# A WKV + 32-expert kernel: first pair's low part by PE and ACT, context scaled first, statistics and scans of pairs three and four moved

## The chip, the cores and the metric

The kernel runs on one core of one Trainium2 chip. The metric is device microseconds (us) of one execution, lower is better. Engines are called PE (TensorE), DVE (VectorE), ACT (ScalarE), POOL (GpSimd) and SP (SyncE, which only starts transfers here). They run their own instruction lists side by side and meet only at semaphores.

## The reference, cut to what matters

```python
# x, ctx: (16, 128, 256); WKV over the 128 tokens of each of 16 batches, 256 channels
x = x + tanh(g_xattn) * wkv(time_decay, time_first, k=layernorm(x), v=ctx)
#   wkv:  state = exp(-exp(decay)) * state + exp(k_t) * [v_t, 1];
#         y_t = (state_v + exp(u + k_t) v_t) / (state_1 + exp(u + k_t))
x = x + tanh(g_ffn) * moe(layernorm(x))
#   moe:  logits = h @ gate_w.T; softmax, top 8 of 32, those under 0.05 dropped, renormalised
#         out = sum over 32 experts e of  c_e * ((silu(h @ Wg_e.T) * (h @ Wu_e.T)) @ Wd_e.T)
#         hidden 256, expert width 96
```

## The kernel before, in words

Tokens are laid out as 8 **pairs** of batches (pair 0 is "pair one" of the title, 256 tokens each) and 4 **groups** of two pairs (512 tokens). The experts' 32 x 96 inner columns are cut into 24 **slices** of 128; a group's slice is a **unit**, so the work is 96 units. All products are made in fp16 with three terms (high x high, low x high, high x low), so everything that PE multiplies exists twice: `xn_hi`/`xn_lo` for the tokens, `w_hi`/`w_lo` for the weights, `h_hi`/`h_lo` for the hidden values.

A pair's **front half**: layernorm statistics, `act_norm1` (ACT), transposes `pe_keys` (PE), `act_exp` (ACT, writes `F`), `act_ctx` (ACT multiplies the context by tanh of the gate), `dve_values` (F times context), two scans `dve_scan`, `dve_sums`, two `dve_inverse`, `dve_mix`, `dve_residual` (adds to `xT`, increments `x2_ready`). The **back half**: `pe_natural` (transpose), statistics, POOL's power -0.5, `act_norm2`, `pe_normalised` (transpose), `act_x_high` (ACT writes `xn_hi`), `dve_x_low` (DVE subtracts, writes `xn_lo`).

A weight slice is loaded into one of four slots of `w_stage`, cast by ACT (`weight_high`), and its low part made by POOL (slices of `POOL_LOWS`, which ACT scales in place first), by PE and ACT (`PE_LOWS` 2, 3, 4: PE forms 64 w - w_hi in PSUM with fp32 and fp16 products, `pe_weight_low`, and ACT copies it out) or by DVE (the others). A slot is loaded again only when its low part is made.

The order is written out by hand per engine. After a head, each engine runs a loop over steps m from -8 to 95. In a full step PE does `gate(m+6)`, `up(m+6)`, `down(m)`; ACT does `act_silu(m+6)` and `act_high`; DVE does `dve_prod(m+6)` (silu times up), `dve_low(m+1)` (h_lo) and `dve_h(m+3)` (times the expert's weight of each token). `down(n)` waits for `dve_low(n)`, `gate(d)` for `act_silu(d-2)`, `up(d)` for `dve_prod(d-3)`. The first four slices' products are cut in two token halves and belong to the head and the negative steps; `m = 2` is the first full step (`prod(8)`). The steps of the pairs' front and back halves are put into this loop by `pair_at(m, two, even, odd)`: `base(g) = 24 g - 30`, so for pair 2 it is m = two - 6, for pair 3 m = odd - 6. The routing of group 0 (`dve_route_logits`, `_weights`, `_spread`, `act_route_exp`) stands just ahead of the loop. `ACT_TABLE_LOAD` is put in wherever ACT changes between Exp and Silu.

`Chain.link` makes an engine wait until its own instruction has ended; without it the engine's queue goes on to the next instruction while one executes. `sem_inc` in `dve_inverse` is such a queue instruction: it lets POOL start the low part of a weight slice (`sums_ready`). The DVE work of pair 2's front half and the low parts of slices 8 to 23 lie in steps -6 to 13.

## Time and profile before

| | us |
|---|---|
| median of 3 runs (range) | 427.93 (427.75 to 427.94) |
| the profiled execution, whole | 428.1 |
| its span, first to last instruction | 426.3 |
| PE busy, x2102 matmuls | 409.3 (96%) |
| DVE busy | 305.2 (72%) |
| ACT busy | 213.2 (50%) |
| POOL busy | 38.8 (9%) |

The span is cut by the work into a head (to 26.8 us: loads, first pair's front half, first weights), the first pairs' products in halves (to 50 us), the change to full units (to 61 us), and the steady loop. A row of a timeline has start, duration, engine, line, operation, tiles and shapes, and in brackets how long the engine was idle before it and what ended that. PEclk is the clock granted to PE, 1.00 for 2.4 GHz and 0.50 for 1.2 GHz.

### The profile page before, as it was taken

The numbers are of one execution on the slowest core, as the hardware profiler recorded it, in microseconds if no ns is written. First come the engines' busy times: TensorE is split into PE (matmuls) and PEld (weight loads), VectorE is DVE, ScalarE is ACT, GpSimd is POOL, SyncE is SP. The second block draws the span as 40 slices with busy tenths as digits, with TensorE's granted clock in tenths as the row PEclk, the third lists the DMA queues.
The fourth block names the chain that finished last, engine by engine and source line by source line (L and its number), as shares of the span: only waits on it lengthen the run. The fifth ranks groups of instructions, "written<-read, shape, count | busy, mean of one in ns | idle before, by whom it ended". The sixth has DMA issues, their size and how long they took to land.

```text
span 426.3 us, 5743 instructions
## 1 busy us (share of the span) xinstructions
PE 409.3 (96%) x2102; PEld 204.6 (48%) x2102; DVE 305.2 (72%) x539; ACT 213.2 (50%) x412; POOL 38.8 (9%) x60
## 2 busy tenths in 40 slices
PE   5979959999999999999999999999999999999996
PEld 3658824444454444444445445444444444444442
DVE  4986888999866897778656898679647555544555
ACT  5778787477559245445459344442244332233232
POOL 3343023033200000101100000100100000000000
PEclk9789989999999999999999999999999999999999
DMA  7937021227000010000000010000000010000001
GB/s 242 291 124 237 36 75 44 100 80 238 24 0 2 0 49 2 0 2 0 0 2 0 2 49 2 1 0 2 0 2 0 2 49 0 2 0 2 0 1 49
DMA packets 11452, 18.23 MB, mean 43 GB/s; under 512 B 1184, under 2 KB 7328, under 8 KB 11424
## 3 DMA queue, kind: packets, MB, share of 16 engines
q1 hardware_dynamic: 11136, 17.83, 12.8%
q8 instruction: 16, 0.26, 0.2%
q14 instruction: 12, 0.10, 0.1%
q10 hardware_dynamic: 288, 0.04, 0.1%
HBM read 15.77 MB, written 2.10 MB: 42 GB/s over the span
## 4 chain that ended last, share of the span: by engine, by line
PE 93%; ACT 2%; DVE 2%; issue 1%; DMA 1%; POOL 0%; DVEq 0%; ACTq 0%
PE ps_gate L852 29%; PE ps_up L852 29%; PE ps_acc L929 28%; PE ps_gate L831 1%; PE ps_h L796 1%; DMA x_nat<-in_x 1%; ACT xn L343 1%; PE ps_h L804 1%; PE ps_gate L843 1%; PE ps_h L784 1%; DVE G L586 1%; PE ps_h L814 1%; DVE h_lo L504 0%; PE ps_h L824 0%; PE ps_acc L784 0%
## 5 line engine op out<-in xcount | busy, mean ns | idle before, releaser
L384 ACT ACTIVATE hidden<-ps_gate 128x512 f32<-128x512 f32 x96 | 57.3, 596 | 179.4 <-PE ps_gate L852 179.1
L656 DVE TENSOR_TENSOR hidden<-hidden,ps_up 128x512 f32<-128x512 f32 x96 | 65.7, 686 | 101.4 <-PE ps_up L852 86.9
L852 PE MATMUL ps_gate<-xn_hi,w_hi 128*128 128x512 f16 (+1 forms) x204 | 75.0, 368 | 0.0
L852 PE MATMUL ps_gate<-xn_lo,w_hi 128*128 128x512 f16 (+1 forms) x204 | 75.0, 368 | 0.0
L852 PE MATMUL ps_gate<-xn_hi,w_lo 128*128 128x512 f16 (+1 forms) x204 | 75.0, 368 | 0.0
L852 PE MATMUL ps_up<-xn_hi,w_hi 128*128 128x512 f16 (+1 forms) x204 | 74.6, 366 | 0.0
L852 PE MATMUL ps_up<-xn_lo,w_hi 128*128 128x512 f16 (+1 forms) x204 | 74.5, 365 | 0.0
L852 PE MATMUL ps_up<-xn_hi,w_lo 128*128 128x512 f16 (+1 forms) x204 | 74.3, 364 | 0.0
L929 PE MATMUL ps_acc<-h_hi,w_hi 128*128 128x512 f16 x192 | 72.8, 379 | 1.4 <-DVE h_lo L504 1.4
L929 PE MATMUL ps_acc<-h_lo,w_hi 128*128 128x512 f16 x192 | 72.8, 379 | 0.0
L929 PE MATMUL ps_acc<-h_hi,w_lo 128*128 128x512 f16 x192 | 72.8, 379 | 0.0
L504 DVE TENSOR_TENSOR h_lo<-hidden,h_hi 128x512 f16<-128x512 f32 x96 | 67.8, 706 | 0.2
L663 DVE TENSOR_TENSOR hidden<-hidden,comb 128x512 f32<-128x512 f32 x96 | 65.9, 687 | 1.2
L391 ACT CAST h_hi<-hidden 128x512 f16<-128x512 f32 x96 | 58.5, 610 | 7.4 <-DVE hidden L663 7.4
L929 PEld LDWEIGHTS ps_acc<-h_hi,w_hi 128*128 128x128 f16 x192 | 18.8, 98 | 25.6 <-DVE h_lo L504 3.6
L852 PEld LDWEIGHTS ps_gate<-xn_hi,w_lo 128*128 128x128 f16 x204 | 20.1, 99 | 21.5 <-issue 0.6
L852 PEld LDWEIGHTS ps_up<-xn_hi,w_hi 128*128 128x128 f16 x204 | 20.0, 98 | 21.4 <-issue 0.5
L852 PEld LDWEIGHTS ps_up<-xn_hi,w_lo 128*128 128x128 f16 x204 | 20.0, 98 | 21.2 <-issue 0.3
L852 PEld LDWEIGHTS ps_up<-xn_lo,w_hi 128*128 128x128 f16 x204 | 20.0, 98 | 21.2 <-issue 0.3
L929 PEld LDWEIGHTS ps_acc<-h_hi,w_lo 128*128 128x128 f16 x192 | 18.8, 98 | 22.7
L929 PEld LDWEIGHTS ps_acc<-h_lo,w_hi 128*128 128x128 f16 x192 | 18.8, 98 | 22.0
L852 PEld LDWEIGHTS ps_gate<-xn_lo,w_hi 128*128 128x128 f16 x204 | 20.2, 99 | 18.9 <-issue 0.3
...
## 6 DMA issues: line engine op xcount, KB each, us to landing
...
par<-in_params ACTq DMA_DIRECT2D x1, 4.0 KB, 2.4
```

Source lines behind the costliest of these rows:

```text
L343: last = nc.scalar.activation(xn1[:, p % 2, i, :], x_nat[:, p % XRING, i, :], ACT.Identity, bias=nm1[:, p, i, :], scale=rs1[:, p, i, :])
L384: nc.scalar.activation(hidden_of(d), bank_of(ps_gate[:, d % 2, :], d), ACT.Silu, scale=GU_UNSCALE).then_inc(silu_ready, 1)
L391: nc.scalar.copy(h_hi[:, n % SRING, :], hidden[:, n % HRING, :]).then_inc(hh_ready, 1)
L504: nc.vector.tensor_tensor(h_lo[:, n % SRING, :], hidden[:, n % HRING, :], h_hi[:, n % SRING, :], ALU.subtract).then_inc(hl_ready, 1)
L586: ch.link(nc.vector.tensor_tensor_scan(flat(G[:, kh]), flat(lam[:, kh]), flat(F[:, p % 2, kh]), 0.0, ALU.mult, ALU.add))
L656: nc.vector.tensor_tensor(h, h, bank_of(ps_up[:, d % 3, :], d), ALU.mult).then_inc(prod_ready, 1)
L663: nc.vector.tensor_tensor(h, h, comb[:, n // NJ % 2, :], ALU.mult).then_inc(h_ready, 1)
L784: last = nc.tensor.transpose(keys[:, kh, i, :], xn1[:, p % 2, i, kh * P:(kh + 1) * P], ident[:])
L796: last = nc.tensor.transpose(nat[:, i, kh * P:(kh + 1) * P], xT[:, kh, at:at + T], ident[:])
L804: last = nc.tensor.transpose(xnT[:, kh, i, :], xn2[:, p % 2, i, kh * P:(kh + 1) * P], ident[:])
L852: last = nc.tensor.matmul(acc, w[:, n % NJ, col], xx[:, kh, tok], start=(kh == 0 and i == 0), stop=(kh == KH - 1 and i == 2))
L929: last = nc.tensor.matmul(ps_acc[:, m, :], w[:, j, col], h[:, n % SRING, :], start=(j == 0 and i == 0), stop=(j == NJ - 1 and i == 2), ski ...
```

## The change

Seven edits, none of which alters the result's definition:

1. `act_ctx(act, 0)` stands ahead of `act_exp(act, 0)`; tanh stands ahead of the exponentials of the parameters.
2. Weight slices are cast in the order 0, 2, 1, 3 (`HIGHS`), and `gate_hi` after the low parts of 2 and 3.
3. Pair 0's `xn_lo`: instead of `dve_x_low(0)`, PE forms xn2^T - xn_hi in a PSUM bank (`pe_first_x_diff`: four fp32 products with the identity, two fp16 ones with its negative) and ACT copies it to fp16 (`act_first_x_low`).
4. Warming products on PE: 28 and 24 become 26, 8, 20 and 12, in other places, into another bank.
5. Statistics of pair 2 go from ACT to DVE (`dve_stats1(2)` in the head). Pair 3's are split: sums in the head, squares at m = -6, POOL's part at m = -6, `act_norm1(3)` from m = 1 to m = -4.
6. DVE head: `x_low(1)` ahead of `weight_low(8)`, `route_logits` ahead of `prod(3)`; both `dve_h` of units 0 and 1 ahead of `prod(6)`.
7. Pair 2's first scan goes from m = -3 to -6, its second from -1 to 2, sums 1 to 2, inverses 2 and 3 to 3 and 4, mix and residual 4 to 5, with POOL's slices 11 and 12; the scans and sums of pairs 3, 5 and 7 go one step later.

```diff
+HIGHS = (0, 2, 1) + tuple(range(3, NJ))
...
+        def act_first_x_low(act):
+            act.wait_ge(xd_ready, 1)
+            nc.scalar.copy(xn_lo[:, :, tokens(0)], ps_up[:, 2, :].rearrange("p (k t) -> p k t", k=KH)).then_inc(xl_ready, 1)
...
             act_norm1(act, 0)
+            act_ctx(act, 0)
             act.wait_ge(u_ready, 2)
             act_exp(act, 0)
-            act_ctx(act, 0)
...
                 if m == -6:
                     act_ctx(act, 2)
+                    act_squares1(ch, 3)
                 if m == -4:
                     act_comb(act, 0)
-                if m == -1:
-                    act_stats1(act, ch, 3)
-                if m == 1:
                     act_norm1(act, 3)
...
-            dve_x_low(dve, 0)
...
-            dve_prod(dve, 2)
+            dve_stats1(dve, ch, 2)
...
-                if (p := pair_at(m, 3, 3, 11)) is not None:
+                if (p := pair_at(m, 0, 3, 12)) is not None:
                     dve_scan(dve, ch, p, 0)
-                if (p := pair_at(m, 5, 4, 12)) is not None:
+                if (p := pair_at(m, 8, 4, 13)) is not None:
                     dve_scan(dve, ch, p, 1)
-                if (p := pair_at(m, 7, 5, 13)) is not None:
+                if (p := pair_at(m, 8, 5, 14)) is not None:
                     dve_sums(dve, ch, p, 0)
                     dve_sums(dve, ch, p, 1)
-                if (p := pair_at(m, 8, 6, 15)) is not None:
+                if (p := pair_at(m, 9, 6, 15)) is not None:
                     dve_inverse(dve, ch, 0)
-                if (p := pair_at(m, 9, 7, 16)) is not None:
+                if (p := pair_at(m, 10, 7, 16)) is not None:
                     dve_inverse(dve, ch, 1)
-                if (p := pair_at(m, 10, 8, 17)) is not None:
+                if (p := pair_at(m, 11, 8, 17)) is not None:
                     dve_mix(dve, ch)
                     dve_residual(dve, p)
...
+        def pe_first_x_diff(pe):
+            pe.wait_ge(xn2_ready, 1)
+            diff = ps_up[:, 2, :]
+            for i in range(PAIR):
+                for kh in range(KH):
+                    nc.tensor.matmul(diff[:, kh * PTOK + i * T:kh * PTOK + (i + 1) * T],
+                                     xn2[:, 0, i, kh * P:(kh + 1) * P], ident[:], start=(i == 0 and kh == 0), stop=False,
+                                     skip_group_check=True)
+            pe.wait_ge(xh_ready, 1)
+            for kh in range(KH):
+                last = nc.tensor.matmul(diff[:, kh * PTOK:(kh + 1) * PTOK], minus[:], xn_hi[:, kh, tokens(0)],
+                                        start=False, stop=(kh == KH - 1), skip_group_check=True)
+            last.then_inc(xd_ready, 1)
...
             pe_weight_low(pe, 4)
+            pe_warm(pe, 12)
             pe_normalised(pe, 0)
             pe.wait_ge(wl_act, len(PE_LOWS))
+            pe_first_x_diff(pe)
             first_high(pe, 0)
```

**PE, end of the head**, before (the 843 and 844 rows are the low part of slice 4, 804 the transposes of pair 0's normalised tokens, 860 the first products of pair 0):

```order
L796 MATMUL ps_up<-ident,xT 128x128 x4
L843 MATMUL ps_gate<-w_stage,wide 128x512
L844 MATMUL ps_gate<-w_hi,minus 128x512
L843 MATMUL ps_gate<-w_stage,wide 128x256
L844 MATMUL ps_gate<-w_hi,minus 128x256
L804 MATMUL ps_up<-ident,xn 128x128 x4
L860 MATMUL ps_gate<-xn_hi,w_hi 128x256
```

and in the changed kernel:

```order
L812 MATMUL ps_up<-ident,xT 128x128 x4
L874 MATMUL ps_gate<-w_stage,wide 128x512
L875 MATMUL ps_gate<-w_hi,minus 128x512
L874 MATMUL ps_gate<-w_stage,wide 128x256
L875 MATMUL ps_gate<-w_hi,minus 128x256
L862 MATMUL ps_acc<-ident 128x256 x12
L835 MATMUL ps_up<-ident,xn 128x128 x4
L821 MATMUL ps_up<-ident,xn 128x128 x4
L826 MATMUL ps_up<-xn_hi,minus 128x256 x2
L891 MATMUL ps_gate<-xn_hi,w_hi 128x256
```

Twelve warming products and the six of the difference now stand ahead of the first products.

**DVE, from the two products after the routing to `prod(8)`**, before (656 is `prod`, 578 `values`, 663 `h`, 504 `low`, 586 a scan, 649 the low part of a weight slice, 591 `sums`):

```order
L656 TENSOR_TENSOR hidden<-hidden,ps_up 128x2x256
L663 TENSOR_TENSOR hidden<-hidden,comb 128x512 x2
L504 TENSOR_TENSOR h_lo<-hidden,h_hi 128x512
L586 SCALAR_TENSOR_TENSOR G<-lam,F 128x516
L656 TENSOR_TENSOR hidden<-hidden,ps_up 128x2x256
L504 TENSOR_TENSOR h_lo<-hidden,h_hi 128x512
L586 SCALAR_TENSOR_TENSOR G<-lam,F 128x516
L663 TENSOR_TENSOR hidden<-hidden,comb 128x512
L649 SCALAR_TENSOR_TENSOR w_lo<-w_stage,w_hi 128x768
```

and in the changed kernel, same place:

```order
L593 TENSOR_TENSOR F<-F,ctxT 128x2x2x128
L601 SCALAR_TENSOR_TENSOR G<-lam,F 128x516
L678 TENSOR_TENSOR hidden<-hidden,comb 128x512 x2
L671 TENSOR_TENSOR hidden<-hidden,ps_up 128x2x256
L519 TENSOR_TENSOR h_lo<-hidden,h_hi 128x512
L671 TENSOR_TENSOR hidden<-hidden,ps_up 128x2x256
L519 TENSOR_TENSOR h_lo<-hidden,h_hi 128x512
L678 TENSOR_TENSOR hidden<-hidden,comb 128x512
L664 SCALAR_TENSOR_TENSOR w_lo<-w_stage,w_hi 128x768
```

The first scan now stands ahead of `prod(6)`, the second is gone from here; it and the sums stand after `prod(8)` and `low(3)`:

```order
L671 TENSOR_TENSOR hidden<-hidden,ps_up 128x512
L519 TENSOR_TENSOR h_lo<-hidden,h_hi 128x512
L601 SCALAR_TENSOR_TENSOR G<-lam,F 128x516
L606 SCALAR_TENSOR_TENSOR G<-G,c_in,F 128x4x128 x2
L678 TENSOR_TENSOR hidden<-hidden,comb 128x512
```

**ACT, ahead of the first full `silu`**, before (391 is `act_high`, 317 `act_ctx(3)`, 303 and 305 weight casts, 343 `act_norm1(3)`, 353 `act_exp(3)`, 384 `silu`):

```order
L391 CAST h_hi<-hidden 128x512
L317 ACTIVATE ctxT<-ctxT,tg 128x2x256
L303 ACTIVATE w_hi<-w_stage 128x768
L343 ACTIVATE xn<-x_nat,nm,rs 128x256 x2
L303 ACTIVATE w_hi<-w_stage 128x768
L305 ACTIVATE w_stage<-w_stage 128x768
L353 ACT_TABLE_LOAD
L353 ACTIVATE F<-ps_h,u_low 128x2x128 x2
L384 ACT_TABLE_LOAD
L384 ACTIVATE hidden<-ps_gate 128x512
```

and in the changed kernel, from a little earlier:

```order
L391 ACTIVATE comb<-ps_h 128x512
L352 ACTIVATE xn<-x_nat,nm,rs 128x256 x2
L404 CAST h_hi<-hidden 128x512
L397 ACTIVATE hidden<-ps_gate 128x2x256
L404 CAST h_hi<-hidden 128x512 x2
L319 ACTIVATE ctxT<-ctxT,tg 128x2x256
L305 ACTIVATE w_hi<-w_stage 128x768 x2
L307 ACTIVATE w_stage<-w_stage 128x768
L362 ACT_TABLE_LOAD
```

`act_norm1(3)` went from between the weight casts to a place ahead of the first `act_high`.

## Rows read from the trace of the kernel before

**Rows 1.** Busy time by stretch: us, PE, PEld, DVE, ACT, POOL busy (instructions), PEclk, DMA share, GB/s

```profile
50.00:61.00 11.00, 6.37 (x43) 3.87 (x41) 10.52 (x14) 7.38 (x19) 2.52 (x3) 0.99 0.12 36
61.00:423.00 362.00, 361.82 (x1769) 169.12 (x1767) 257.27 (x435) 168.50 (x323) 20.25 (x31) 1.00 0.06 20
```

**Rows 2.** Waits of PE from 26 to 62 us: total, times, longest

```profile
PE ps_h L784 <- ACT xn L343: 3.4, 1, 3.4
```

**Rows 3.** Busy time by stretch again, cut where the granted clock changes

```profile
6.20:9.60 3.40, 1.49 (x12) 0.91 (x9) 1.69 (x11) 2.55 (x6) 1.06 (x2) 1.00 0.95 307
9.60:16.40 6.80, 5.78 (x27) 4.32 (x28) 6.46 (x7) 5.59 (x10) 1.65 (x2) 0.50 1.06 369
26.70:30.10 3.40, 3.28 (x16) 2.39 (x17) 3.11 (x3) 2.73 (x3) 1.84 (x2) 0.50 0.03 8
54.00:57.40 3.40, 1.97 (x9) 0.51 (x7) 3.33 (x6) 1.41 (x7) 1.77 (x2) 1.00 0.00 0
```

**Rows 4.** Timeline of DVE, ACT and PE in the head

```profile
9.62 0.43 DVE L578 TENSOR_TENSOR F<-F,ctxT 128x256 f32<-128x256 f32 x1 [1.63 <-ACT ctxT L317]
...
24.30 1.03 ACT L362 ACTIVATE xn<-ps_up,nm,rs 128x256 f32<-128x256 f32 x2
...
21.64 1.13 PE L843 MATMUL ps_gate<-w_stage,wide 128*128 128x512 f32 x2 [1.06 <-ACT w_hi L303]
...
23.25 0.27 PE L844 MATMUL ps_gate<-w_hi,minus 128*128 128x256 f16 x1
...
26.82 0.37 PE L860 MATMUL ps_gate<-xn_hi,w_hi 128*128 128x256 f16 x1 [0.77 <-ACT xn_hi L368]
```

**Rows 5.** Line 843, fp32 products of the weights' low parts: ns min/median/max

```profile
L843 PEld LDWEIGHTS ps_gate<-w_stage,wide x8: 186/190/201, 16.4 to 22.8; 128*128 128x128 f32 x8
```

**Rows 6.** Timeline of DVE, routing to the first full product

```profile
43.29 0.47 DVE L624 MAX8 e<-E 128x8 f32<-128x32 f32 x4 [0.38 <-ACT E L372]
...
50.30 0.69 DVE L656 TENSOR_TENSOR hidden<-hidden,ps_up 128x512 f32<-128x512 f32 x1 [1.11 <-PE ps_up L852]
...
55.36 1.23 DVE L586 TENSOR_TENSOR_SCAN G<-lam,F 128x516 f32<-128x516 f32 x1
56.62 0.69 DVE L663 TENSOR_TENSOR hidden<-hidden,comb 128x512 f32<-128x512 f32 x1
...
60.23 1.53 DVE L591 SCALAR_TENSOR_TENSOR G<-G,c_in,F 128x512 f32<-128x512 f32 x2
...
65.86 0.69 DVE L656 TENSOR_TENSOR hidden<-hidden,ps_up 128x512 f32<-128x512 f32 x1 [3.38 <-ACT hidden L384]
```

**Rows 7.** Timeline of ACT, ahead of the first full silu

```profile
57.34 0.62 ACT L391 CAST h_hi<-hidden 128x512 f16<-128x512 f32 x1 [1.93 <-DVE hidden L663]
...
59.22 1.08 ACT L343 ACTIVATE xn<-x_nat,nm,rs 128x256 f32<-128x256 f32 x2
60.20 0.83 ACT L303 ACTIVATE w_hi<-w_stage 128x768 f16<-128x768 f32 x1
...
65.23 0.60 ACT L384 ACTIVATE hidden<-ps_gate 128x512 f32<-128x512 f32 x1
```

**Rows 8.** Timeline of DVE and POOL, steps 9 to 12

```profile
93.02 0.69 DVE L656 TENSOR_TENSOR hidden<-hidden,ps_up 128x512 f32<-128x512 f32 x1 [0.76 <-PE ps_up L852]
...
98.59 1.64 POOL L499 TENSOR_TENSOR w_lo<-w_stage,w_hi 128x768 f16<-128x768 f32 x1 [3.71 <-DVEq L596]
...
99.20 1.59 DVE L504 TENSOR_TENSOR h_lo<-hidden,h_hi 128x512 f16<-128x512 f32 x1
...
104.29 0.69 DVE L504 TENSOR_TENSOR h_lo<-hidden,h_hi 128x512 f16<-128x512 f32 x1
```

**Rows 9.** Timeline of POOL, the scale of pair 3

```profile
55.54 1.02 POOL L480 TENSOR_SCALAR ve<-dev 128x2 f32<-128x2 f32 x1 [15.63 <-ACTq L328]
...
57.94 0.29 POOL L482 TENSOR_TENSOR nm<-less,rs 128x2 f32<-128x2 f32 x1
```

**Rows 10.** Busy time by stretch, from `prod(8)` to `low(12)`; columns as in rows 1

```profile
65.86:104.29 38.43, 38.43 (x184) 17.95 (x183) 36.97 (x46) 25.78 (x54) 9.59 (x9) 1.00 0.33 108
```

More of the change, by code:

```diff
@@ L317, in act_ctx, with act_sums @@
             nc.scalar.activation(v, v, ACT.Copy, scale=tg[:, 0:1]).then_inc(ctx_ready, 1)
-        def act_stats(act, ch, src, p, tot, less, dev, ready):
+        def act_sums(ch, src, p, tot, less):
             for i in range(PAIR):
@@ L323, in act_stats, with act_squares @@
             ch.link(nc.scalar.activation(less[:, p], tot[:, p], ACT.Copy, scale=-1.0 / C))
+        def act_squares(ch, src, p, less, dev, ready):
             for i in range(PAIR):
@@ L328, in act_stats, with act_sums1, act_squares1 @@
             nc.scalar.sem_inc(ready, 1)
-        def act_stats1(act, ch, p):
+        def act_sums1(act, ch, p):
             act.wait_ge(x_loaded[p], 16)
-            act_stats(act, ch, x_nat[:, p % XRING], p, tot1, less1, dev1, var1_ready)
+            act_sums(ch, x_nat[:, p % XRING], p, tot1, less1)
+        def act_squares1(ch, p):
+            act_squares(ch, x_nat[:, p % XRING], p, less1, dev1, var1_ready)
         def act_stats2(act, ch, p):
             act.wait_ge(nat_ready, p + 1)
-            act_stats(act, ch, tail_at(p).rearrange("p (s c) -> p s c", c=C), p, tot2, less2, dev2, var2_ready)
+            nat = tail_at(p).rearrange("p (s c) -> p s c", c=C)
+            act_sums(ch, nat, p, tot2, less2)
+            act_squares(ch, nat, p, less2, dev2, var2_ready)
         def act_norm1(act, p):
@@ L400, in _ @@
             act.wait_ge(par_loaded, 2 * 16)
+            nc.scalar.activation(tg[:], par[:, 4:6], ACT.Tanh)
             nc.scalar.activation(rate[:], par[:, 0:2], ACT.Exp).then_inc(rate_ready, 1)
-            nc.scalar.activation(tg[:], par[:, 4:6], ACT.Tanh)
             act.wait_ge(rate_ready, 1)
@@ L410, in _ @@
             act_norm1(act, 0)
+            act_ctx(act, 0)
             act.wait_ge(u_ready, 2)
             act_exp(act, 0)
-            act_ctx(act, 0)
             act_norm1(act, 1)
             act_exp(act, 1)
-            for j in range(4):
-                weight_high(act, j)
-            nc.scalar.activation(gate_hi[:], gate_w[:], ACT.Copy, scale=WSCALE).then_inc(gates_ready, 1)
+            weight_high(act, 0)
+            weight_high(act, 2)
+            weight_high(act, 1)
+            weight_high(act, 3)
             act_weight_low(act, 2)
@@ L421, in _ @@
             act_weight_low(act, 3)
+            nc.scalar.activation(gate_hi[:], gate_w[:], ACT.Copy, scale=WSCALE).then_inc(gates_ready, 1)
             weight_high(act, 4)
@@ L537, in _ @@
                     pool_scale1(pool, ch, p)
-                if (p := pair_at(m, 8, None, 15)) is not None and p < 4:
+                if (p := pair_at(m, 9, None, 15)) is not None and p < 4:
                     pool.wait_ge(sums_ready, KH * p + 1)
                     pool_weight_low(pool, 11 if p == 2 else 18)
-                if (p := pair_at(m, 9, None, 16)) is not None and p < 4:
+                if (p := pair_at(m, 10, None, 16)) is not None and p < 4:
                     pool.wait_ge(sums_ready, KH * p + 2)
@@ L733, in _ @@
                     dve_x_low(dve, p)
+                if m == -4:
+                    dve_h(dve, 0)
+                    dve_h(dve, 1)
                 if (d := projected_at(m)) is not None:
                     dve_prod(dve, d)
-                if m in (-4, -3):
-                    dve_h(dve, m + 4)
                 if m in (-3, -2):
@@ L830, in pe_warm @@
             for _ in range(count):
-                nc.tensor.matmul(ps_gate[:, 1, 0:PTOK], spare[:, 0:P], spare, start=True, stop=True)
+                nc.tensor.matmul(ps_acc[:, 1, 0:PTOK], spare[:, 0:P], spare, start=True, stop=True)
         def pe_weight_low(pe, j):
-            pe.wait_ge(wh_ready, j + 1)
+            pe.wait_ge(wh_ready, HIGHS.index(j) + 1)
             if j == PE_LOWS[0]:
@@ L938, in _ @@
             pe.wait_ge(ident_ready, 1)
-            pe_warm(pe, 28)
+            pe_warm(pe, 26)
             pe_keys(pe, 0)
+            pe_warm(pe, 8)
             pe_keys(pe, 1)
-            pe_warm(pe, 24)
+            pe_warm(pe, 20)
             pe_weight_low(pe, 2)
```

21 lines of the change are left out of this document (12 added, 9 removed).

## The prediction, written before the changed kernel was run

> **What bounds the kernel now.** I read the busy time by stretch first [rows 1]. From 61 us to the end PE is busy 361.82 of 362.00 us: this part is PE's own work, and the change gives PE no less of it. What can move is when that part is reached. Between 50 and 61 us PE is busy only 6.37 of 11.00 us while DVE is busy 10.52; ahead of it, in the head, PE works in short pieces between waits. The list of PE's waits has one large row near 60 us, 3.4 us for `act_norm1(3)` [rows 2]. Then I followed the engine that PE waits for. DVE comes from the routing (43.29), loses 1.11 us waiting for `up(6)`, does a scan, and reaches `h(2)` at 56.62 [rows 6]; ACT waits for `h(2)` until 57.34, and then works without a pause through `act_norm1(3)`, weight casts and two table loads to the first full silu at 65.23 [rows 7]; DVE waits 3.38 us for that and starts `prod(8)` at 65.86 [rows 6]. So the bound on the loop's start is the chain routing, DVE, ACT, `prod(8)`, not PE. From `prod(8)` on PE never stops up to 104.29 us, but DVE has little room either: 36.97 us busy of 38.43 [rows 10]. That is the stretch into which the change moves a scan and the sums.
>
> **Step 1, the head.** `dve_values(0)` waited 1.63 us for the scaled context until 9.62 [rows 4]. With `act_ctx(0)` ahead of the exponentials, where ACT waited for pair 0's transposes anyway, it can go once the first exponential has ended, about 8.65: pair 0 is 1.0 us earlier on DVE up to its second statistics. The weight order 0, 2, 1, 3 takes the PE low parts out of ACT's way, so `act_norm2(0)`, before at 24.30 [rows 4], is then held by DVE and POOL: 1.3 us earlier, 23.0. The new difference on PE costs part of that. It has four fp32 products, which load weights twice each at 190 ns a load [rows 5]. If products hide the loads, four quarter-width products take 0.9 us; if each load stands alone, 8 x 0.19 = 1.5 us; I take 1.2. They run while ACT writes `xn_hi`, and with the two fp16 ones they end 0.6 us after the place where the first products could have begun. So the first products start 1.3 - 0.6 = 0.7 us earlier, at 26.1 instead of 26.82. The Trainium skill ("TensorE: Matmul & The Clock Gate", Weight-path perf modes) has the fast weight load on for weights of 128 columns that are not FP32. The 190 ns loads agree with that, and by it alone the 1.5 us end would be right and the sum 0.3 us less.
>
> The clock is the larger part. From 26.7 to 30.1 us PE was granted 0.50 and was busy 3.28 us [rows 3]; at 1.00 this is 1.64 us of work, so 1.64 us are there to win. Before that fall PE had stood still for most of the time since 23.5. The change fills that place with 12 warming products and the difference. I take it that the clock stays at 1.00: after 54.0 to 57.4, with PE busy 1.97 of 3.40, it was still granted, and after 6.2 to 9.6, with 1.49, it fell to 0.50 and stayed so for 6.8 us [rows 3]. The head is 0.7 + 1.64 = 2.3 us earlier, and so is everything that hangs on PE up to the logits of group 0. The bound from below is a fall of the clock, in the rivals.
>
> Warming products elsewhere, `gate_hi`'s place and the tanh order cost nothing: PE or ACT would wait there. Pair 2's statistics on DVE lie where it waits for pair 1's `xn_hi`, and there PE and ACT are what pair 1 waits for; were that cover gone, they would cost 1 to 1.5 us.
>
> **Step 2, routing to h(2).** `route_logits` now has `prod(3)` behind it, in a wait of 0.38 us for the exponential [rows 6]; it costs 0.6, so 0.25 us is lost: routing begins 2.05 us earlier, at 41.25. From there to `h(2)` DVE had 13.3 us. Gone are the second scan, 1.23 us, and the wait of 1.11 us for `up(6)`, because the first scan and both `h` fill it [rows 6]; 2.4 us with the gap after the link. `h(2)` would be 2.05 + 2.4 = 4.45 us earlier. Against this stands the added wait: `act_norm1(3)` now stands ahead of `act_high(0)`, and waits for POOL's three instructions, 2.7 us before (55.54 to 58.23) [rows 9]. They begin when the squares end at about 46.5, so `act_high(0)` goes at 50.3 at the latest, 49.3 if POOL takes a third less (its first instruction is a bare 128x2 one at 1.02). Behind it wait `low(0)` and `down(0)`; DVE comes to `low(0)` at 50.3. The price is 0 to 0.6 us, I take 0.3. `h(2)` is 4.15 us earlier, 52.5.
>
> **Step 3, ACT to prod(8).** From `act_high(2)` to the silu ACT has no pause [rows 7]. Only `act_norm1(3)` leaves it, 60.20 - 59.22 = 0.98 us. `prod(8)` comes 4.15 + 0.98 = 5.15 us earlier, at 60.7. PE reaches `down(3)` before `low(3)` is there and waits: it is no longer the bound.
>
> **Step 4, what the moved work costs.** From `prod(8)` DVE now has the scan, 1.23, and the sums, 1.53 [rows 6]. Its waits for PE in this stretch were 0.76 [rows 8] and a short one of 0.2, and these are eaten first: net 1.76 us. There is one more cost. `inverse(1)` of pair 2 stands behind `low(5)` with nothing to hold back its `sem_inc`, and DVE is late there, so POOL starts slice 12 while DVE still has `low(5)` to begin. That is how `low(11)` took 1.59 us beside POOL's 98.59 to 100.23, against 0.69 alone [rows 8]: 0.9 us. Before, pair 2's second inverse had `values(3)` with its link ahead. Sum 2.66 us. The Trainium skill ("GPSIMD Engine Reference", Key points) says that POOL shares its SBUF interfaces with VectorE and that instructions with two SBUF inputs contend. The 1.59 us row agrees; without such a rule the sum would be 0.9 us better.
>
> `low(12)` ended at 104.9, and PE's `down(12)` was there at the same moment, so PE had no room left [rows 8]. So what DVE gives up by then, PE gives up too: the gain left is 5.15 - 2.66 = 2.5 us. After it DVE has over 1 us of room a step (257.27 us busy of 362 [rows 1]), which also hides the one-step shift of pairs 5 and 7: nothing. The profiled execution was 428.1, 1.8 over its span, and the median 427.93: **425.4 us**.
>
> **The rivals.**
> A, the pair of POOL and DVE don't collide at `low(5)`: 0.9 more, and with POOL's short scale 0.3 more; 424.3. For it: `low(3)` before stood beside POOL and was not stretched. Against: there DVE started first. Chance 0.14.
> B, the clock falls once in the head, after the keys of pair 1 or after the low part of slice 3, where PE now has gaps. The low part of slice 4 took 1.9 us at 1.00 (21.64 to 23.52) [rows 4] and would take up to 1.9 more at 0.50, of which DVE's and POOL's way to 23.0 hides some 0.8: 1.1 us lost, 426.5. For it: such a fall after 9.6 [rows 3]. Against: eight warming products between the keys. Chance 0.23.
> C, the moved work is hidden, because PE rather than DVE is late from 61 us on: all of step 3 stays, 422.8. For it: no PE wait there before. Against: 36.97 of 38.43. Chance 0.09.
> D, it does not do what it says: the context had no one waiting on the end's path, the difference takes as long as the subtraction and POOL's wait costs the whole 1 us; the gain is used up, 427.6. Chance 0.08.
> E, slower: PE stays at 0.50 from 9.6 us until after the difference. Three low parts at double length, then the warming products (12 x 0.21) and the difference (2.5 to 3 us) all stand ahead of the first products, which then start at about 33 instead of 26.1; the clock's 1.64 is won, and 6.9 lost against step 1. The end is 425.4 + 6.9 = 432.3. It decides if warming does not bring the clock back by about 17 us; before, 5.78 busy of 6.80 us brought it back [rows 3]. Chance 0.04.
>
> **How the numbers follow.** My own case has 0.42, with its own spread of 0.6 (0.3 for `norm1(3)`, 0.3 for the difference). The range from 423.5 to 427.1 takes in A and B and leaves out C, E and most of D, 0.18. What can be told from no change is 0.2%, 0.86 us, so 427.07. Faster: 0.42 + 0.14 + 0.09 + 0.23 less 0.02 for B's edge is 0.86. Same: D and edges, 0.09. Slower: E and a second fall of the clock, 0.05.
>
> **What would show it.** Step 1: first `values` at about 8.7, first products of pair 0 near 26.1 in spacing of 0.11 us, PEclk 1.00 from 6.2 to 60 us. Step 2: `h(2)` near 52.5, PE's 3.4 us row for `norm1(3)` gone. Step 3: `prod(8)` near 60.7. Step 4: PE waits of 2 to 4 us in all between 60 and 100 us for `h_lo` and a weight's low part, DVE without a wait there, one `low` of about 1.6 us near 70. If `prod(8)` comes at 60.7 and the time is 423, step 4 is wrong; if `prod(8)` is late, one of the first three. If the clock has a second stretch of 0.50 in the head, B or E has come.

## The result, and the profile after

The changed kernel takes **424.80 us** (median of 4 runs, 424.58 to 424.97) against 427.94 (427.75 to 428.07) for the kernel before, measured beside it: ratio 0.9927 (95% interval 0.9909 to 0.9944), 3.1 us less. The forecast was 425.4 with a range of 423.5 to 427.1 and 0.86 for faster: sign and range hold, the gain is 0.6 us larger than forecast. The profiled execution took 424.75 us with a span of 423.0 (before 428.1 and 426.3). PE executes 24 matmuls more and is busy 407.2 us instead of 409.3.

The rows of the page on the granted clock and on the chain that ended last:

```profile
PEclk9999999999999999999999999999999999999999
...
PE 79%; DVE 12%; ACT 4%; issue 3%; POOL 1%; DMA 1%; DVEq 0%; ACTq 0%
```

and the chain of the kernel before:

```profile
PE 93%; ACT 2%; DVE 2%; issue 1%; DMA 1%; POOL 0%; DVEq 0%; ACTq 0%
```

The clock of PE never falls. In the chain DVE now holds 12% instead of 2%, and ACT 4% instead of 2%.

Busy time by stretch, columns as in [rows 1]; the first two lines answer to lines of [rows 3], the third to [rows 1], the last runs from about `prod(8)` to `low(12)` as [rows 10] does:

```profile
9.60:16.40 6.80, 5.19 (x31) 3.52 (x32) 6.37 (x7) 6.05 (x11) 2.61 (x2) 1.00 1.06 369
26.70:30.10 3.40, 3.40 (x33) 3.05 (x32) 3.22 (x3) 3.37 (x5) 2.36 (x2) 1.00 0.38 116
50.00:61.00 11.00, 9.70 (x47) 4.50 (x46) 6.76 (x11) 9.38 (x15) 0.00 (x0) 1.00 0.24 72
61.00:105.00 44.00, 40.25 (x187) 17.95 (x188) 43.40 (x55) 26.89 (x56) 10.82 (x10) 1.00 0.36 117
```

The stretch that was granted 0.50 before (26.7 to 30.1, 16 products) now carries 33 products at 1.00. From 50 to 61 us PE is busy 9.70 instead of 6.37, and DVE 6.76 instead of 10.52: the idle time has changed hands. From 61 to 105 us DVE is busy 43.40 of 44.00 and PE 40.25. PE is no longer the bound there.

Waits of PE from 26 to 110 us (total, times, longest), against [rows 2]:

```profile
PE ps_acc L960 <- DVE h_lo L519: 3.4, 4, 1.0
PE ps_gate L883 <- POOL w_lo L514: 0.9, 1, 0.9
...
PE ps_h L812 <- DVE xT L621: 0.4, 1, 0.4
```

and one more line of the kernel before, 26 to 62 us:

```profile
PE ps_acc L929 <- DVE h_lo L504: 1.2, 2, 1.0
```

The 3.4 us wait for `act_norm1(3)` is gone. The waits for `h_lo` have grown from 1.2 us (two) to 3.4 us (four), and 0.9 for POOL's low part of a weight slice and 0.4 for pair 2's residual have come.

Timeline of DVE, against [rows 4], [rows 6], [rows 8]:

```profile
8.66 0.42 DVE L593 TENSOR_TENSOR F<-F,ctxT 128x256 f32<-128x256 f32 x1 [0.72 <-ACT F L362]
...
40.67 0.47 DVE L639 MAX8 e<-E 128x8 f32<-128x32 f32 x4
...
50.27 0.69 DVE L519 TENSOR_TENSOR h_lo<-hidden,h_hi 128x512 f16<-128x512 f32 x1 [0.52 <-ACT h_hi L404]
...
52.08 0.68 DVE L678 TENSOR_TENSOR hidden<-hidden,comb 128x512 f32<-128x512 f32 x1
...
60.34 0.69 DVE L671 TENSOR_TENSOR hidden<-hidden,ps_up 128x512 f32<-128x512 f32 x1 [3.97 <-ACT hidden L397]
...
61.54 1.23 DVE L601 TENSOR_TENSOR_SCAN G<-lam,F 128x516 f32<-128x516 f32 x1
62.80 1.54 DVE L606 SCALAR_TENSOR_TENSOR G<-G,c_in,F 128x512 f32<-128x512 f32 x2
...
70.01 1.54 DVE L519 TENSOR_TENSOR h_lo<-hidden,h_hi 128x512 f16<-128x512 f32 x1
...
90.58 1.54 DVE L519 TENSOR_TENSOR h_lo<-hidden,h_hi 128x512 f16<-128x512 f32 x1
...
95.89 1.54 DVE L519 TENSOR_TENSOR h_lo<-hidden,h_hi 128x512 f16<-128x512 f32 x1
...
100.94 0.69 DVE L519 TENSOR_TENSOR h_lo<-hidden,h_hi 128x512 f16<-128x512 f32 x1
```

`values(0)` starts at 8.66 (9.62 before), the routing at 40.67 (43.29), `h(2)` at 52.08 (56.62), `prod(8)` at 60.34 (65.86), `low(12)` at 100.94 (104.29). So the loop's first full product comes 5.52 us earlier, and 40 us later only 3.35 are left, which is the span's gain of 3.3. The moved scan (61.54) and sums (62.80) stand in between, and three `h_lo` take 1.54 us instead of 0.69. Two of these, `low(10)` and `low(11)`, were long before as well, with 1.79 and 1.59 us; the one at 70.01, `low(5)`, is new.

Timeline of ACT, against [rows 4] and [rows 7]:

```profile
22.96 1.02 ACT L371 ACTIVATE xn<-ps_up,nm,rs 128x256 f32<-128x256 f32 x2
...
48.64 1.09 ACT L352 ACTIVATE xn<-x_nat,nm,rs 128x256 f32<-128x256 f32 x2 [1.49 <-POOL nm L497]
49.63 0.60 ACT L404 CAST h_hi<-hidden 128x512 f16<-128x512 f32 x1
...
59.70 0.60 ACT L397 ACTIVATE hidden<-ps_gate 128x512 f32<-128x512 f32 x1
```

`norm1(3)` waits 1.49 us for POOL at 48.64, and `act_high(0)` can only go behind it, at 49.63. The first full silu starts at 59.70 (65.23).

Timeline of PE at the end of the head (821 and 826 are the new difference, 891 the first products of pair 0):

```profile
24.03 0.66 PE L835 MATMUL ps_up<-ident,xn 128*128 128x128 f32 x4 [1.19 <-ACT xn L371]
24.53 1.06 PE L821 MATMUL ps_up<-ident,xn 128*128 128x128 f32 x8
25.42 0.38 PE L826 MATMUL ps_up<-xn_hi,minus 128*128 128x256 f16 x2
25.64 0.27 PE L891 MATMUL ps_gate<-xn_hi,w_hi 128*128 128x256 f16 x1
```

The eight fp32 rows (four products, each in two parts) take 1.06 us, and the first products start at 25.64 (26.82). Timeline of POOL, against [rows 9]; then two low parts of weight slices:

```profile
46.08 0.53 POOL L495 TENSOR_SCALAR ve<-dev 128x2 f32<-128x2 f32 x1 [9.08 <-ACTq L332]
...
48.39 0.22 POOL L497 TENSOR_TENSOR nm<-less,rs 128x2 f32<-128x2 f32 x1
67.01 1.64 POOL L514 TENSOR_TENSOR w_lo<-w_stage,w_hi 128x768 f16<-128x768 f32 x1 [18.41 <-DVEq L611]
69.05 1.96 POOL L514 TENSOR_TENSOR w_lo<-w_stage,w_hi 128x768 f16<-128x768 f32 x1 [0.40 <-DVEq L611]
```

### The profile page after: what moved, and what is told of

Its sections match the earlier page's. It is cut to its first block, busy times and chain, and to the rows that moved or that the text cites. A ratio compares the mean times of both kernels' runs of the same rounds, so it can differ in the third digit from the quotient of the medians.

```text
span 423.0 us, 5787 instructions
## 1 busy us (share of the span) xinstructions
PE 407.2 (96%) x2126; PEld 204.0 (48%) x2126; DVE 305.7 (72%) x544; ACT 211.9 (50%) x404; POOL 38.3 (9%) x59
## 4 chain that ended last, share of the span: by engine, by line
PE 79%; DVE 12%; ACT 4%; issue 3%; POOL 1%; DMA 1%; DVEq 0%; ACTq 0%
PE ps_acc L960 25%; PE ps_gate L883 25%; PE ps_up L883 25%; DVE G L612 2%; DVE h_lo L519 2%; DVE hidden L671 2%; DVE G L601 1%; DVE G L606 1%; DVE w_lo L664 1%; DMA x_nat<-in_x 1%; PE ps_h L812 1%; PE ps_h L835 1%; ACT L397 1%; PE ps_h L845 1%; POOL rs L496 1%
## 5 line engine op out<-in xcount | busy, mean ns | idle before, releaser
L883 PEld LDWEIGHTS ps_gate<-xn_hi,w_hi 128*128 128x128 f16 x204 | 19.9, 98 | 19.7 <-POOL w_lo L514 1.4
```

The lines of the kernel that those rows point to most:

```text
L883: last = nc.tensor.matmul(acc, w[:, n % NJ, col], xx[:, kh, tok], start=(kh == 0 and i == 0), stop=(kh == KH - 1 and i == 2))
```

## The experiments

"Before" in these results is always the kernel before on the same chip: 428.11 us beside the first four experiments, 427.79 beside the next four, 427.69 beside the last three. Starting times of the profile differ by up to 0.4 us from one profiled execution to another: in the changed kernel and five of those below, which all have its head, the routing starts between 40.59 and 41.02 us. What is compared between kernels is safer as a distance inside one trace. For each execution there is a mean granted clock; only the profiled one shows where the clock fell. A fall as long as the one before at 26.7 us, 3.4 us at 0.50, takes 1.7 of some 424 us from it, 0.004.

**Does the warming matter?** The 8 products between the keys and the 12 ahead of the normalised tokens are taken out.

```diff
             pe_keys(pe, 0)
-            pe_warm(pe, 8)
             pe_keys(pe, 1)
...
             pe_weight_low(pe, 4)
-            pe_warm(pe, 12)
             pe_normalised(pe, 0)
```

> The changed kernel without the eight warming products between pair 0's and pair 1's keys and without the twelve ahead of pair 0's last transposes. My theory (the clock is 1.6 us or more of the 3.1 us gained): PEclk has a stretch of 0.50 before 27 us, the difference on PE takes about twice its 1.06 us, pair 0's first products start at 27 or later instead of 25.64, prod(8) 1.7 to 3.7 us later than 60.34, and the time is 426.5 to 428.5. Rival (the warming products only fill time, ACT and DVE set the head): prod(8) stays at 60.3 and the time at 424.8.

Measured: 426.48 us, ratio 0.9949 (0.9929 to 0.9969), but the executions fall into two groups: two at 424.61 and 424.85 with a mean clock of 0.996 and 0.995, three at 426.48, 426.48 and 426.49 with 0.992 and 0.991. The profiled one is of the first group:

```profile
9.51:12.92 3.41, 3.16 (x15) 2.48 (x16) 3.27 (x5) 2.20 (x5) 0.00 (x0) 0.50 1.05 398
26.70:30.10 3.40, 3.40 (x34) 3.05 (x32) 3.19 (x4) 3.37 (x5) 2.18 (x2) 1.00 0.41 116
```

One fall in the head is there and costs nothing: from the first `values` (8.47) to `prod(8)` (60.15) it is 51.68 us, exactly as in the changed kernel (8.66 to 60.34). Why it is free is not shown; probably what the slow products delay there, the weights' low parts, is waited for behind other things as well (in the changed kernel ACT waits 0.91 us for the weights' DMA ahead of 20.51). The executions with a mean clock of 0.991 to 0.992 have a second fall's worth of half clock and lose 1.7 us. Where it lies no profile shows. The three slower executions lie at the lower edge of the range expected, 426.5 to 428.5; the two others fit the rival, and so does the profiled one in every starting time.

**The edit of the title.** Pair 0's low part goes back to DVE; the difference on PE and ACT's copy are gone.

```diff
             act_x_high(act, 0)
-            act_first_x_low(act)
...
             dve_sums(dve, ch, 1, 0)
+            dve_x_low(dve, 0)
...
-            pe_first_x_diff(pe)
             first_high(pe, 0)
```

> The changed kernel with pair 0's low part of the tokens back on DVE, between the two sums of pair 1, and neither the difference on PE nor the copy on ACT; all else as changed. My theory (the title's first edit is worth nothing by itself, since the difference costs PE 0.6 us and DVE's subtraction ran beside the first products): first products about 25.1, prod(8) within 0.3 us of 60.34, time 424.5 to 425.1. Rival (DVE was the one that had no time there): pair 1's residual is 1.3 us later, prod(8) 0.7 to 1.2 us later, time 425.5 to 426.0.

Measured: 425.19 us (425.05 to 426.53), ratio 0.9943 (0.9926 to 0.9961). PE's row:

```profile
25.69 0.27 PE L891 MATMUL ps_gate<-xn_hi,w_hi 128*128 128x256 f16 x1 [0.77 <-ACT xn_hi L377]
```

ACT's cast of `xn_hi` in this kernel, and then in the changed one:

```profile
24.96 0.59 ACT L377 CAST xn_hi<-ps_up 128x512 f16<-128x512 f32 x1 [0.75 <-PE ps_up L835]
```

```profile
24.73 0.59 ACT L377 CAST xn_hi<-ps_up 128x512 f16<-128x512 f32 x1 [0.75 <-PE ps_up L835]
```

Without the difference PE waits 0.77 us for `xn_hi` and starts 0.73 us behind the start of the cast; with it, 0.91 us behind (24.73 to 25.64). So the four fp32 products fill that wait, and the two fp16 ones, which need `xn_hi` themselves, cost 0.2 us. The first products start at the same time in the two kernels only because the cast is 0.23 us later here. `prod(8)` is 0.2 us later (60.51 against 60.34), no more than two executions differ by, and the end at most 0.4; the intervals of the two ratios overlap. So no gain of this edit by itself is shown. The 426.53 is the one execution of four with a mean clock of 0.996, the others had 1.000.

**Context ahead of the exponentials**, undone:

```diff
             act_norm1(act, 0)
-            act_ctx(act, 0)
             act.wait_ge(u_ready, 2)
             act_exp(act, 0)
+            act_ctx(act, 0)
```

> The changed kernel with the context of pair 0 scaled behind the exponentials, as before; all else as changed. My theory: values of pair 0 at 9.6 instead of 8.66 and everything behind it up to prod(8) 1.0 us later, time 425.7 (425.4 to 426.0). Rival (ACT's casts or the loads of the weights hold pair 0's second normalisation anyway): 424.8.

Measured: 425.81 us (425.80 to 425.96), ratio 0.9952 (0.9935 to 0.9968). `values(0)` waits 1.63 us again and starts at 9.73, the first products at 26.71, `prod(8)` at 61.41. All three are 1.07 us later, and so is the end by 1.0. What is won at 9 us in the head is carried whole to 425 us.

**Second scan and sums one step earlier**, into DVE's wait for the first full silu:

```diff
-                if (p := pair_at(m, 8, 4, 13)) is not None:
+                if (p := pair_at(m, 7, 4, 13)) is not None:
                     dve_scan(dve, ch, p, 1)
-                if (p := pair_at(m, 8, 5, 14)) is not None:
+                if (p := pair_at(m, 7, 5, 14)) is not None:
                     dve_sums(dve, ch, p, 0)
```

> The changed kernel with pair 2's second scan and its sums one step earlier (m = 1 instead of 2), so that they stand ahead of h(4) and prod(8), where DVE waited 3.97 us for the first full silu; the scans and sums of pairs 3, 5 and 7 also move back by one step where the same numbers hold them, not at all. My theory (from prod(8) to low(12) the time is DVE's own work): prod(8) stays at 60.3, DVE's wait ahead of it shrinks to about 1.2 us, low(12) comes 2.2 to 2.8 us earlier, time 422.4 (422.0 to 423.0). Rival (POOL's low part of slice 11 or ACT sets this stretch): within 0.5 us of 424.8.

Measured: **422.57 us** (422.41 to 422.61), ratio 0.9874 (0.9860 to 0.9889).

```profile
55.65 1.23 DVE L601 TENSOR_TENSOR_SCAN G<-lam,F 128x516 f32<-128x516 f32 x1
...
60.30 0.69 DVE L671 TENSOR_TENSOR hidden<-hidden,ps_up 128x512 f32<-128x512 f32 x1 [1.13 <-ACT hidden L397]
...
62.77 0.69 DVE L671 TENSOR_TENSOR hidden<-hidden,ps_up 128x512 f32<-128x512 f32 x1 [0.58 <-ACT hidden L397]
...
98.71 0.68 DVE L519 TENSOR_TENSOR h_lo<-hidden,h_hi 128x512 f16<-128x512 f32 x1
```

`prod(8)` stays at 60.30: DVE's wait ahead of it shrinks from 3.97 to 1.13, since the scan and the sums lie in it. Of their 2.77 us, 0.58 comes back as a wait for the next silu. `low(12)` is 2.23 us earlier, and so is the end. So ahead of `prod(8)` ACT sets the pace and DVE has room; behind it DVE sets the pace.

**POOL only after DVE's `h_lo`.** In the inverses of pairs 2 and 3 DVE first waits for its own `h_lo`; the increment that lets POOL start stood in DVE's queue, which ran ahead.

```diff
-        def dve_inverse(dve, ch, kh):
+        def dve_inverse(dve, ch, kh, low_made=None):
+            if low_made is not None:
+                dve.wait_ge(hl_ready, low_made)
...
-                    dve_inverse(dve, ch, 0)
+                    dve_inverse(dve, ch, 0, m + 2 if p < 4 else None)
...
-                    dve_inverse(dve, ch, 1)
+                    dve_inverse(dve, ch, 1, m + 2 if p < 4 else None)
```

> The changed kernel with one more wait in each inverse of pairs 2 and 3: DVE waits for the end of its own last h_lo before it lets POOL start the low part of slices 11, 12, 18 and 19, so POOL no longer stands beside an h_lo. My theory (POOL's two-input subtraction holds up DVE's h_lo by 0.85 us each time): the h_lo near 70, 90 and 96 us take 0.69 instead of 1.54, low(12) comes 2.0 to 2.5 us earlier, and the time is 423.1 (422.3 to 424.0). Rival (the 1.54 us are made up elsewhere, as POOL then holds up the next DVE instruction): the reciprocals or the slice's low part grow by as much and the time stays at 424.8.

Measured: **422.85 us** (422.70 to 422.88), ratio 0.9886 (0.9861 to 0.9911).

```profile
70.19 0.68 DVE L519 TENSOR_TENSOR h_lo<-hidden,h_hi 128x512 f16<-128x512 f32 x1
...
90.14 0.69 DVE L519 TENSOR_TENSOR h_lo<-hidden,h_hi 128x512 f16<-128x512 f32 x1
...
94.60 0.69 DVE L519 TENSOR_TENSOR h_lo<-hidden,h_hi 128x512 f16<-128x512 f32 x1
...
99.03 0.69 DVE L519 TENSOR_TENSOR h_lo<-hidden,h_hi 128x512 f16<-128x512 f32 x1
```

The three long `h_lo` are short again, 0.68 to 0.69 us, and `low(12)` is 1.91 us earlier. Three times 0.85 is 2.55, and `prod(8)` to `low(12)` is 2.06 us shorter (38.54 instead of 40.60), so the four waits cost 0.5 us together. Nearly all of it is at the second inverse of each pair, which stands right behind its `h_lo`: there 0.62 us is saved instead of 0.85. At the first inverses another instruction stands between, and the wait costs next to nothing. POOL's four instructions take 1.64, 1.65, 2.24 and 1.65 us, against 1.64, 1.96, 1.91 and 1.95 in the changed kernel. The Trainium skill ("GPSIMD Engine Reference", Key points) says that POOL shares its SBUF interfaces with VectorE and that VectorE instructions with two SBUF inputs contend for them. This pair of kernels agrees, with 1.54 against 0.69 us.

**`norm1(3)` later on ACT**, behind `act_high` of m = -2 instead of ahead of `act_high(0)`:

```diff
                     act_comb(act, 0)
-                    act_norm1(act, 3)
                 if (n := cast_at(m)) is not None:
                     act_high(act, n)
+                if m == -2:
+                    act_norm1(act, 3)
```

> The changed kernel with the normalisation of pair 3 on ACT behind the second h_hi (m = -2) instead of ahead of the first (m = -4). My theory (its wait for POOL, 1.49 us on ACT, holds up the first h_hi and with it DVE by 0.52 us): DVE has no wait at low(0), h(2) and prod(8) 0.4 to 0.5 us earlier, time 424.3. Rival (the normalisation then stands in front of the third h_hi and gives it back): 424.8.

Measured: 424.53 us (424.14 to 424.82), ratio 0.9926 (0.9904 to 0.9948). `low(0)` no longer waits (49.59 against 50.27), `prod(8)` starts at 59.65 and `low(12)` at 100.24, 0.7 us earlier each, of which 0.1 is there at the routing already (40.59 against 40.67). So the wait for POOL has a price of 0.6 us by the trace. The profiled execution took 424.14, the others up to 424.82: in the medians 0.3 is seen, in the ratios nothing. So it is shown for the stretch, not for the end.

**Second scan back ahead of `h(2)`, sums at m = 1:**

```diff
-                if (p := pair_at(m, 8, 4, 13)) is not None:
+                if (p := pair_at(m, 5, 4, 13)) is not None:
                     dve_scan(dve, ch, p, 1)
-                if (p := pair_at(m, 8, 5, 14)) is not None:
+                if (p := pair_at(m, 7, 5, 14)) is not None:
```

> The changed kernel with pair 2's second scan back at m = -1 and its sums back at m = 1, as in the kernel before; all else, the inverses and the first scan too, as changed. My theory (the scan costs 1.26 us ahead of h(2) but frees as much behind prod(8), and the sums cost nothing in DVE's wait for the first silu): prod(8) at 61.6, low(12) at 99.4 instead of 100.94, time 423.3 (422.8 to 424.0). Rival (moving the scan behind prod(8) is what made the changed kernel faster): 426 or more.

Measured: 424.32 us (424.06 to 424.81), ratio 0.9923 (0.9901 to 0.9945). This expectation missed by 1.0.

```profile
61.95 0.69 DVE L671 TENSOR_TENSOR hidden<-hidden,ps_up 128x512 f32<-128x512 f32 x1 [2.40 <-ACT hidden L397]
...
64.42 0.69 DVE L671 TENSOR_TENSOR hidden<-hidden,ps_up 128x512 f32<-128x512 f32 x1 [0.58 <-ACT hidden L397]
...
69.15 0.69 DVE L671 TENSOR_TENSOR hidden<-hidden,ps_up 128x512 f32<-128x512 f32 x1 [0.21 <-PE ps_up L883]
69.76 1.75 DVE L519 TENSOR_TENSOR h_lo<-hidden,h_hi 128x512 f16<-128x512 f32 x1
...
100.98 0.69 DVE L519 TENSOR_TENSOR h_lo<-hidden,h_hi 128x512 f16<-128x512 f32 x1
```

`prod(8)` is 1.61 us later than in the changed kernel. Of this 0.35 was there at the routing already (41.02 against 40.67); 1.26 is the scan, which now delays `h(2)` and with it ACT. Behind it 2.77 us of scan and sums are gone, but 0.58 and 0.21 of waits have come and `low(5)` takes 1.75 instead of 1.54: nothing is left at `low(12)` (100.98 against 100.94). The profiled execution is the worst of the four, though: it had PE at 0.51 from 64.5 to 67.9 us, where one of those waits is one for PE. The other three, with a mean clock of 1.000, took 424.06, 424.07 and 424.56, all below the 424.58 to 424.97 of the changed kernel. So moving scan and sums behind `prod(8)` gained nothing; it cost up to 0.7 us. The scan, with the sums in DVE's wait in both kernels, is worth 1.5 us more in the place tried above (422.57) than in its old one.

**The version that follows from these:** scan and sums one step earlier, POOL after `h_lo`, `norm1(3)` later, as above, and the cast of slice 11 behind the first full silu instead of ahead of it.

```diff
+                if m == 2:
+                    weight_high(act, 11)
...
-                if OPEN + 2 <= m + 10 < NJ:
+                if OPEN + 2 <= m + 10 < NJ and m != 1:
                     weight_high(act, m + 10)
```

> The changed kernel with the scan and sums one step earlier (e4), POOL behind the h_lo (e5), pair 3's normalisation later (e6), and the weight slice 11 cast on ACT behind the first full silu instead of ahead of it. My theory: the first full silu is 1.6 us earlier on ACT and another 0.4 by e6, prod(8) near 58.8, and PE's waits between 50 and 105 us fall from 4.8 us to about 1; time 420.0 (419.3 to 421.0). Rival (the parts take the same microseconds): 421.5 to 422.6.

Measured: **420.08 us** (419.88 to 420.26), ratio 0.9823 (0.9802 to 0.9843). It beats both kernels, the changed one by 4.7 us. PE's waits from 50 to 105 us and DVE's `low(12)`:

```profile
PE ps_gate L888 <- POOL w_lo L517: 0.7, 1, 0.7
PE ps_acc L965 <- DVE h_lo L522: 0.4, 1, 0.4
```

```profile
58.74 0.68 DVE L676 TENSOR_TENSOR hidden<-hidden,ps_up 128x512 f32<-128x512 f32 x1
...
96.31 0.69 DVE L522 TENSOR_TENSOR h_lo<-hidden,h_hi 128x512 f16<-128x512 f32 x1
```

PE's waits there are 1.1 us instead of 4.7. `prod(8)` starts at 58.74 and `low(12)` at 96.31, 4.63 us earlier than in the changed kernel, the whole gain. The cast's new place was not run by itself; the other three parts, 2.23, 1.91 and 0.6 us at `low(12)`, already add up to 4.7, so either it adds nothing or the parts overlap.

**The kernel before with the warming alone** (bank, 26, 8, 20, 12 as in the change):

```diff
-                nc.tensor.matmul(ps_gate[:, 1, 0:PTOK], spare[:, 0:P], spare, start=True, stop=True)
+                nc.tensor.matmul(ps_acc[:, 1, 0:PTOK], spare[:, 0:P], spare, start=True, stop=True)
...
-            pe_warm(pe, 28)
+            pe_warm(pe, 26)
             pe_keys(pe, 0)
+            pe_warm(pe, 8)
             pe_keys(pe, 1)
-            pe_warm(pe, 24)
+            pe_warm(pe, 20)
...
             pe_weight_low(pe, 4)
+            pe_warm(pe, 12)
             pe_normalised(pe, 0)
```

> The kernel BEFORE with one edit: the warming products as in the changed kernel (26, 8 between the keys, 20, and 12 ahead of pair 0's last transposes, into the other bank). My theory (the clock is 1.64 us of the head's gain by itself): PEclk 1.00 from 6 us to at least 57 us, pair 0's first products at 26.6 in spacing of 0.11 us, prod(8) 1.8 us earlier than 65.86, time 426.2 (425.9 to 426.6). Rival (the clock's gain in the head is lost again in DVE's work before the loop): 427.5 or more.

Measured: 427.54 us (10 runs, 426.10 to 428.70), ratio 0.9993 (0.9976 to 1.0010): as a median, nothing. Five executions, with a mean clock of 0.995 to 0.996, took 426.10 to 427.33 (four of them at most 426.47); five, with 0.991 to 0.992, took 427.74 to 428.70. The profiled one (426.47):

```profile
26.70:30.10 3.40, 3.40 (x32) 3.04 (x32) 3.11 (x4) 3.37 (x5) 2.03 (x2) 1.00 0.03 6
59.60:63.10 3.50, 3.50 (x10) 1.26 (x9) 1.20 (x2) 3.45 (x5) 0.00 (x0) 0.51 0.44 117
```

Here PE is granted 1.00 from 9.6 to 16.4 and from 26.7 to 30.1 us, where it fell to 0.50 before. From its first products (26.62) to the routing (41.63) it is 15.01 us, where the kernel before took 16.47 (26.82 to 43.29), so the clock is worth 1.5 us there. The routing starts 1.66 us and `prod(8)` (64.22) 1.64 us earlier than in the profiled execution before, and the time is 1.6 less than its 428.1; against the median beside it, 1.2 (expected was 426.2, 1.5 less). The fall that is left lies near 60 us, where the kernel before has one too. But the kernel before, too, took 426.29 to 426.52 us in five of its 25 executions beside this one, at a mean clock of 0.991 to 0.992; five others with 0.991 took 427.31 to 427.69. Warming shifts how often the clock falls; by itself it does not hold it.

**The kernel before with warming, context first, weight order and `gate_hi`'s place** (the low part on DVE, the pairs as before):

```diff
+HIGHS = (0, 2, 1) + tuple(range(3, NJ))
...
+            act_ctx(act, 0)
             act.wait_ge(u_ready, 2)
             act_exp(act, 0)
-            act_ctx(act, 0)
...
-            for j in range(4):
+            for j in (0, 2, 1, 3):
                 weight_high(act, j)
...
```

> The kernel BEFORE with the head's edits alone: warming as changed, context and tanh first, weight order 0, 2, 1, 3 and gate_hi behind; pair 0's low part stays on DVE, and nothing of pairs 2 and 3 moves. My theory (the head gives 2.8 us and all else of the change nets to 0.3): first products at 25.7, routing at 40.6 instead of 43.29, prod(8) at 63.1, low(12) at 101.6, time 425.1 (424.8 to 425.5). Rival (the moved statistics and scans are what carries the head's gain to the loop): 426 or more.

Measured: 425.95 us (10 runs, 425.40 to 427.81), ratio 0.9971 (0.9952 to 0.9990). Six executions with a mean clock of 0.995 to 0.996 took 425.40 to 426.18, four with 0.992 took 427.03 to 427.81. In the profiled one (425.65) the routing starts at 40.57, `prod(8)` at 63.15, behind the old wait of 3.38 us, and `low(12)` at 101.57: each 2.7 us earlier than in the profiled execution before, as expected, and so is the span's end (423.6 against 426.3). The first group of times is still 0.3 to 1.1 us over the expected 425.1, which was counted from a median of the kernel before. So the head alone is worth 2.7 us from trace to trace, and 2.0 of the medians (425.65 against 427.69), where executions with fewer falls stand on the other side as well.

**Weight order 0, 1, 2, 3** in the changed kernel:

```diff
-HIGHS = (0, 2, 1) + tuple(range(3, NJ))
+HIGHS = tuple(range(NJ))
...
-            weight_high(act, 0)
-            weight_high(act, 2)
-            weight_high(act, 1)
-            weight_high(act, 3)
+            for j in range(4):
+                weight_high(act, j)
```

> The changed kernel with the weight slices cast in the order 0, 1, 2, 3 again. My theory (pair 0's second normalisation is held by DVE and POOL, and the fifth slice's cast by its load, so ACT has room): first products within 0.2 us of 25.64, time 424.8 to 425.0. Rival (the low part of slice 2, made later, pushes the context of pair 1 and slice 3's low part): 425.8.

Measured: 426.67 us (10 runs, 425.07 to 426.90), ratio 0.9973 (0.9953 to 0.9992). Four executions with a mean clock of 1.000 took 425.07 to 425.21, six with 0.996 took 426.57 to 426.90. In the profiled one `norm2(0)` starts at 23.23 instead of 22.96 and `prod(8)` at 60.63. Kernels with the changed head spread as far there (`norm2(0)` at 22.88 to 23.30), so the trace does not show a price; the times at 1.000 are 0.3 us above the changed kernel's. So the order by itself is worth 0.3 us at most, close to what was expected; but six of ten executions lose the clock once and 1.6 us with it, which was not expected.

## Why the prediction held, and where it missed

**What bounds it.** The chain routing, DVE, ACT, `prod(8)` was the one to shorten: with the head's edits alone every station of it, and the end, comes 2.7 us earlier. The 3.4 us row of PE went away. That DVE has little room behind `prod(8)` is confirmed from two sides: work taken away from DVE there (the scan and sums, or the long `h_lo`) moves the end by 2.2 and 1.9 us.

**Step 1, the head.** `values(0)`: 8.65 forecast, 8.66 measured, and worth 1.0 us when undone. `norm2(0)`: 23.0 and 22.96. The mis-sized term is the difference on PE: "they end 0.6 us after the place where the first products could have begun". They end 0.2 us after it (the distance from the cast of `xn_hi` to the first products is 0.91 us with the difference, 0.73 without). The four fp32 products lie wholly in PE's wait for `xn_hi`; their eight rows took 1.06 us up to the end of the last, against the 1.2 taken, and from their start to that of the fp16 ones 0.89, so the case in which products hide the loads came. The first products came 1.18 us earlier, not 0.7. From there to the routing 1.64 less 0.25 was forecast, 1.39, and 1.44 came (16.47 to 15.03 us). With the warming alone it was 1.46, with nothing lost at `prod(3)`; so the clock gave 1.5 rather than 1.64, and `prod(3)` took hardly anything. 1.18 and 1.44 are the 2.62 us by which the routing started earlier, where 2.05 was forecast.

**Step 2.** `h(2)`: 52.5 forecast, 52.08 measured (4.54 us earlier instead of 4.15). From the routing on, 2.1 was forecast and 1.92 came, because the wait for POOL was dearer than the 0.3 taken: 0.52 us of idle DVE, and 0.6 us when it is moved. POOL's three instructions took 2.5 us, so the case in which they take a third less did not come.

**Step 3.** `prod(8)`: 60.7 forecast, 60.34 measured; from `h(2)` on 0.98 us was forecast and came.

**Step 4.** 2.66 us was to be given back between `prod(8)` and `low(12)`; 2.17 was (5.52 less 3.35). The long `low(5)` came as predicted, at 70.01 with 1.54 us. What was missed is that the long ones are shorter than in [rows 8]: three times 1.54, where 1.79 and 1.59 stood before. So the two that were there already gave 0.3 us back. PE's waits for `h_lo` and `w_lo` between 60 and 100 us are 3.4 us, within the 2 to 4 forecast (the fourth wait for `h_lo`, 1.0 us, lies ahead of that, at 50 us); a wait of 0.4 us for pair 2's residual was not forecast.

**The sum.** 5.15 less 2.66 was 2.5; measured 5.52 less 2.17 is 3.35. The head and step 4 were each mis-sized by about 0.5 us in the same direction, 0.4 by the difference on PE and 0.3 by the long `h_lo`; step 2 was 0.2 off the other way.

**A fall of the clock that was left out.** The prediction says that the clock was still granted after 54.0 to 57.4 us. Behind the next stretch, PE's 3.4 us wait for `act_norm1(3)`, it was not; in the kernel before:

```profile
57.40:60.80 3.40, 0.45 (x4) 0.45 (x5) 3.40 (x5) 3.40 (x6) 0.75 (x2) 1.00 0.37 113
60.90:64.20 3.30, 3.30 (x9) 1.18 (x8) 1.51 (x3) 3.25 (x6) 0.00 (x0) 0.50 0.38 124
```

PE was busy throughout the slow stretch, and the changed kernel has no such stretch. In the kernel before DVE then waits for PE twice between `prod(8)` and `low(12)`, 0.24 and 0.76 us. Step 4 counts these waits as room for the moved work; they may as well be the price of this fall, up to 1.0 us, which would have gone with it. Step 4's sum is the same either way, and no run separates the two.

**The rivals.** A did not come: POOL and DVE collide at `low(5)`. C did not: DVE is the bound, not PE. D and E did not. B did not come in the changed kernel, whose four executions were all at 1.000. But it is not far: with the 20 warming products out, or with another weight order, three of five and six of ten executions lose 1.7 and 1.6 us, where B's price was 1.1. Whether those falls lie where B put them was not seen. That a fall can hit one execution and spare the next was not in the prediction.

**Where the gain is.** The kernel before with edits 1, 2 and 4 took 425.65 in its profiled execution, 2.0 us less than the median beside it and 2.3 less than 427.94. From trace to trace it is 2.7. Edits 3 and 5 to 7 then bring 2.8 us at `prod(8)` (63.15 to 60.34), but 0.6 at `low(12)` (101.57 to 100.94) and in the span (423.6 to 423.0), and 0.9 in the whole time (425.65 to 424.75). The move of the pairs' work therefore gave back two thirds or more of what it won: it filled an idle place of PE by loading DVE a few us later.

**Open.** Where the second fall of the clock lies in those executions was not seen. What makes one execution fall and another not was not tested.
